# Value projections computed token-major for two heads at once, in a two-layer transformer kernel

**Trace summary.** One profiled execution on the slowest core, in us unless ns is written; L12 is line 12 of the kernel. 1 busy time (PEld: TensorE's weight loads), 2 busy tenths in 40 slices (PEclk: granted clock), 3 DMA queues, 4 the chain that ended last, 5 costly groups with the idle time before them and its releaser, 6 DMA issues. The chain is left out here.

```text
span 1390.3 us, 21029 instructions
## 1 busy us (share of the span) xinstructions
PE 1230.5 (89%) x6466; PEld 983.0 (71%) x6466; DVE 1103.6 (79%) x2420; ACT 862.2 (62%) x1717; POOL 991.3 (71%) x928
## 2 busy tenths in 40 slices
PE   1257987999999999999999999999999999816798
PEld 1236875788777778877777887777788777515688
DVE  5984125788888888888888888888888887597874
ACT  2663223777767677776767777666777776416633
POOL 2564326888888888888888888888888887360464
PEclk9977998999999999999999999999999999957979
DMA  5000000000000000000000000000000000020001
GB/s 177 0 1 1 0 13 0 16 1 16 1 16 16 2 16 1 16 1 17 16 1 16 2 16 1 16 16 1 16 1 16 1 5 1 0 95 1 0 1 61
DMA packets 11677, 20.74 MB, mean 15 GB/s; under 512 B 1329, under 2 KB 7985, under 8 KB 11569
## 3 DMA queue, kind: packets, MB, share of 16 engines
q1 hardware_dynamic: 10992, 17.14, 3.9%
q10 hardware_dynamic: 576, 2.26, 0.4%
HBM read 17.30 MB, written 2.10 MB: 14 GB/s over the span
## 5 line engine op out<-in xcount | busy, mean ns | idle before, releaser
L770 POOL TENSOR_TENSOR a_g<-a_g,a_e 128x128 f32<-128x128 f32 (+7 forms) x256 | 365.3, 1427 | 52.0 <-ACT a_e L649 50.2
L640 ACT ACTIVATE a_g<-a_scores 128x128 f32<-128x128 f32 (+7 forms) x256 | 166.2, 649 | 174.2 <-PE a_scores L79 123.2
L991 PE MATMUL a_bank<-a_wt,a_v 128*128 128x512 f32 (+3 forms) x768 | 266.2, 490 | 2.3 <-DVE a_wt L873 1.3
L649 ACT ACTIVATE a_e<-a_e,a_nmax 128x128 f32<-128x128 f32 (+7 forms) x256 | 197.1, 770 | 88.0 <-DVE a_nmax L834 88.0
L873 DVE COPY a_wt<-a_bank 128x512 f32<-128x512 f32 (+3 forms) x384 | 209.0, 551 | 21.7 <-PE a_bank L974 18.4
L991 PEld LDWEIGHTS a_bank<-a_wt,a_v 128*128 128x128 f32 x768 | 139.6, 191 | 101.2 <-issue 80.8
L824 DVE CUSTOM_DVE_ANT_0 a_e<-a_scores,a_g 128x128 f32<-128x128 f32 (+7 forms) x256 | 190.0, 751 | 10.9 <-POOL a_g L762 6.4
L853 DVE SCALAR_TENSOR_TENSOR a_rot_b<-a_bank,a_bias,a_sin 64x512 f32<-64x512 f32 x256 | 191.9, 750 | 3.7
L974 PE MATMUL a_bank<-ident,a_g 128*128 128x128 f32 x1152 | 184.9, 274 | 6.9 <-DVE a_z_lo L892 3.3
L777 POOL TENSOR_TENSOR a_rot_a<-a_rot_a,a_rot_b 128x512 f32<-128x512 f32 x128 | 164.8, 1287 | 24.4 <-DVE a_rot_b L853 24.4
L762 POOL TENSOR_TENSOR a_g<-a_g,a_tri 128x128 f32<-128x128 f32 x256 | 117.8, 460 | 84.8 <-ACT a_g L640 83.5
(11 more groups left out here) (209 smaller groups left out, 2572.4 us busy)
## 6 DMA issues: line engine op xcount, KB each, us to landing
a_raw<-in_w_qkv SPq DMA_DIRECT2D x16, 385.5 KB, 3.0
acc<-in_x SPq DMA_DIRECT2D x4, 512.0 KB, 12.0
a_raw_o<-in_w_o SPq DMA_DIRECT2D x16, 128.0 KB, 2.9
out<-acc SPq DMA_DIRECT2D x4, 512.0 KB, 2.9
f_idx<-in_idx ACTq DMA_DIRECT2D x2, 688.0 KB, 6.8
f_idx<-in_idx ACTq DMA_DIRECT2D x1, 768.0 KB, 9.8
b_w_in<-in_w_in SPq DMA_DIRECT2D x1, 768.0 KB, 6.9
b_w_raw<-in_w_fc SPq DMA_DIRECT2D x1, 640.0 KB, 3.9
```

The lines of the kernel that those rows point to most:

```text
L640: act.activation(g[:, j % 4, 0:(j + 1) * P], scores[j % 2][:, 0:(j + 1) * P], ACT.Sign).then_inc(sign_done, 1)
L649: act.activation(r, r, ACT.Exp, bias=nmax[:, w.batch, t:t + 1], scale=1.0).then_inc(exp_done, 1)
L770: pool.tensor_tensor(a, a, e[:, t % 4, 0:(t + 1) * P], ALU.mult).then_inc(mult_done, 1)
L991: last = pe.matmul(bank[:, a:CH], v[:, w.batch, k, :], wt[c][:, k, a:CH], start=(k == 0), stop=(k == 4 * c + 3))
```

**Timings so far.**

| what | value |
|---|---|
| median of 3 runs | 1390.38 us |
| the profiled execution's own time | 1392.2 us |
| its span in the profile | 1390.3 us |
| mean granted TensorE clock | 0.95 |
| busy share of the span | PE 89%, VectorE 79%, GpSimd 71%, ScalarE 62% |
| landing of one load of w_qkv (385.5 KB), median | 3.0 us |

**Computes.**

```python
q = jnp.einsum('bpd,hde->bphe', resid_pre, W_Q) + b_Q
k = jnp.einsum('bpd,hde->bphe', resid_pre, W_K) + b_K
v = jnp.einsum('bpd,hde->bphe', resid_pre, W_V) + b_V
q = _apply_rotary(q, cos, sin)
k = _apply_rotary(k, cos, sin)
scores = jnp.einsum('bqhd,bkhd->bhqk', q, k) / ATTN_SCALE
scores = jnp.where(causal, scores, 0)
max_v = jnp.max(jnp.abs(scores), axis=-1, keepdims=True)
sgn = jnp.sign(scores)
attn_w = sgn * jnp.exp(sgn * scores - max_v)
attn = attn_w / (jnp.sum(jnp.abs(attn_w), axis=-1, keepdims=True) + 1e-06)
z = jnp.einsum('bkhd,bhqk->bqhd', v, attn)
out = jnp.einsum('bqhd,hdm->bqm', z, W_O) + b_O
```

**Patch.** Values of two heads at once are projected token-major: 128 tokens of the input are the weights of the systolic array and the two heads' 256 value columns stream through, two token tiles to a bank. Two such jobs a slot replace the two head-major projections, and the two transpose jobs go. The bias becomes a row on all partitions, added by VectorE as it copies the bank to SBUF; the two ScalarE copies of before go. Of the twelve copies of attention weights per unit, two (jobs 6 and 10, 512 columns each) move from VectorE to ScalarE. Values run one slot earlier, so there is a new first slot, ahead of which the first pair's value weights and bias row are loaded. Score tiles in SBUF are packed to their causal sizes, and there are three value buffers in place of two.

```diff
-    JOBS = [... ("tr", 0, 2), ("proj", 1, V0), ("tr", 0, 3),
-            ("out", -1, 0), ("out", -1, 1), ("tr", 0, 4), ("vtr", 1, 0), ("proj", 1, V1),
-            ("tr", 0, 5), ("out", -1, 2), ("tr", 0, 6), ("vtr", 1, 1), ("out", -1, 3),
+    JOBS = [... ("tr", 0, 2), ("val", 0, 0), ("tr", 0, 3),
+            ("out", -1, 0), ("out", -1, 1), ("tr", 0, 4), ("val", 0, 1),
+            ("tr", 0, 5), ("out", -1, 2), ("tr", 0, 6), ("out", -1, 3),
             ("tr", 0, 7)]
...
+        def values_of(slot, k):
+            n = 2 * slot.h + slot.o + 2
+            return n // 2, 2 * (n % 2) + k
...
 sync engine
+            def load_v(p):
+                wait(sp, wvlo_done, p)
+                for i in range(2):
+                    sp.dma_start(raw_v[:, i, :, :].rearrange("p k n -> p (k n)"),
+                                 w_qkv[2 * p + i, :, 2 * MQKV:3 * MQKV]).then_inc(rawv_in, 16)
+                if p == 0:
+                    sp.dma_start(bv_rows, w_qkv[0:H, :, 3 * MQKV + 2],
+                                 allow_slow_non_contiguous=True).then_inc(bv_out, 16)
+                    sp.wait_ge(bv_out, 16)
+                if p >= 2:
+                    sp.wait_ge(v_done, 8 * (p - 1))
+                sp.dma_start(bv[:, p % 2, :], bv_rows[2 * p:2 * p + 2, :].rearrange("h n -> (h n)")
+                             .partition_broadcast(P)).then_inc(bv_in[p % 2], 16)
...
+            load_v(0)
+            slot(Unit(0, -2))
             slot(Unit(0, -1))
...
 ScalarE
-                act.activation(w_hi[:, 2, :, :], raw[:, 2 * MQKV:3 * MQKV]...
+            def values_hi_of(p):
+                act.wait_ge(rawv_in, 32 * (p + 1))
+                if p >= 2:
+                    act.wait_ge(val_done, 8 * (p - 1))
+                act.activation(wv_hi[:, p % 2, :, :, :], raw_v[:, :, :, :].rearrange("p h k n -> p k h n"),
+                               ACT.Copy).then_inc(wvhi_done, 1)
...
-                    act.activation(vt[:, c, :], place(w, "proj", V0 + c)[:, :], ACT.Identity,
-                                   bias=bias[:, 2:3]).then_inc(vt_done, 1)
...
-                    act.activation(v[:, w.batch, 4 * c:4 * c + 4, :], place(w, "vtr", c)...
+                def weights_t(d, job):
...
+                    act.wait_ge(tr_done, w.count(12, job + 1))
+                    if (w + -1).exists():
+                        act.wait_ge(pv_done, (w + -1).count(2, half + 1))
+                    src = place(w, "tr", job)[:, 0:(b - a) * P].rearrange("p (k n) -> p k n", n=P)
+                    act.activation(wt[half][:, a:b, col:col + P], src, ACT.Copy).then_inc(wta_done, 1)
...
-                sign(0, 2); qk_upper(1, 0); sign(0, 3); exp(0, 1); total(0, 0); sign(0, 4)
+                sign(0, 2); qk_upper(1, 0); sign(0, 3); weights_t(-1, 10); exp(0, 1); total(0, 0); sign(0, 4)
...
-                z_upper(-1, 1); sign(0, 6); exp(0, 5); total(0, 3); weights_qk_hi(1); values_t(1, 0)
-                sign(0, 7); exp(0, 6); values(1, 0); qk_upper(1, 2); values_t(1, 1); total(0, 4)
-                sign(1, 0); weights_v_hi(1); values(1, 1); exp(0, 7); total(0, 5); qk_upper(1, 3)
+                z_upper(-1, 1); sign(0, 6); exp(0, 5); total(0, 3); weights_qk_hi(1); weights_values_hi()
+                sign(0, 7); exp(0, 6); qk_upper(1, 2); total(0, 4)
+                sign(1, 0); weights_v_hi(1); exp(0, 7); total(0, 5); weights_t(0, 6); qk_upper(1, 3)
+            values_hi_of(0)
+            slot(Unit(0, -2))
             qk_hi_of(0)
...
 GpSimd
+            def values_lo_of(p):
+                pool.wait_ge(wvhi_done, p + 1)
+                pool.tensor_tensor(wv_lo[:, p % 2, :, :, :], raw_v[:, :, :, :].rearrange("p h k n -> p k h n"),
+                                   wv_hi[:, p % 2, :, :, :].bitcast(F32), ALU.subtract).then_inc(wvlo_done, 1)
...
+            values_lo_of(0)
+            slot(Unit(0, -2))
             qkv_lo_of(0, 2, 1)
...
 VectorE
+                def values(k):
...
+                    dve.wait_ge(val_done, 4 * q + job + 1)
+                    dve.wait_ge(bv_in[q // 2 % 2], 16 * (q // 4 + 1))
+                    if q >= 3:
+                        p, batch = (q - 3) // 2, (q - 3) % 2
+                        dve.wait_ge(pv_done, Unit(2 * p + 1, batch).count(2, 2))
+                    src = place(u, "val", k)[:, :].rearrange("p (t n) -> p t n", t=2)
+                    dve.tensor_tensor(v[q % 3][:, 2 * job:2 * job + 2, :], src,
+                                      bv[:, q // 2 % 2, :].unsqueeze(1).to_broadcast([P, 2, 2 * DH]),
+                                      ALU.add).then_inc(v_done, 1)
...
-                reciprocals(-1, 1); magnitudes(0, 2); weights_t(-1, 10); weights_t(-1, 11)
+                reciprocals(-1, 1); magnitudes(0, 2); weights_t(-1, 11)
...
-                weights_t(0, 3); magnitudes(0, 6); add_out(-1, 0); negate(0, 6); reciprocals(0, 0)
-                add_out(-1, 1); weights_t(0, 4); magnitudes(0, 7); weights_t(0, 5); add_out(-1, 2)
-                weights_t(0, 6); negate(0, 7); add_out(-1, 3)
+                values(0); weights_t(0, 3); magnitudes(0, 6); add_out(-1, 0); negate(0, 6); reciprocals(0, 0)
+                add_out(-1, 1); weights_t(0, 4); magnitudes(0, 7); values(1); weights_t(0, 5); add_out(-1, 2)
+                negate(0, 7); add_out(-1, 3)
...
 TensorE
-                    for k in range(4):
-                        last = pe.transpose(bank[:, k * P:(k + 1) * P], vt[:, c, k * P:(k + 1) * P],
-                                            ident[:, :])
-                    last.then_inc(vtr_done, 1)
+                def values(k):
...
+                    q, job = values_of(u, k)
+                    p, batch = q // 2, q % 2
+                    pe.wait_ge(wvlo_done, p + 1)
+                    bank = take_bank(pe, u, "val", k)
+                    for i in range(2):
+                        r = slice(batch * S + (2 * job + i) * P, batch * S + (2 * job + i + 1) * P)
+                        last = split_products(pe, bank[:, i * 2 * DH:(i + 1) * 2 * DH],
+                                              [(xt_hi[:, kt, r], xt_lo[:, kt, r], wv_hi[:, p % 2, kt, :, :],
+                                                wv_lo[:, p % 2, kt, :, :]) for kt in range(KT)])
+                    last.then_inc(val_done, 1)
...
-                project(1, V0); transposes(0, 3); output(-1, 0); score(0, 7); output(-1, 1)
-                transposes(0, 4); values_transpose(1, 0); project(1, V1); score(1, 0); transposes(0, 5)
-                output(-1, 2); transposes(0, 6); score(1, 1); values_transpose(1, 1); output(-1, 3)
+                values(0); transposes(0, 3); output(-1, 0); score(0, 7); output(-1, 1)
+                transposes(0, 4); values(1); score(1, 0); transposes(0, 5)
+                output(-1, 2); transposes(0, 6); score(1, 1); output(-1, 3)
                 transposes(0, 7)
+            slot(Unit(0, -2))
             slot(Unit(0, -1))
```

More of the change, by code:

```diff
@@ L428, with heads_block @@
 RAW = 3 * KT * DH + 3
-def heads_block(nc, w_qkv, w_o, acc, xt_hi, xt_lo, ident, raw, raw_o, tri, cos, sin,
+def heads_block(nc, w_qkv, w_o, acc, xt_hi, xt_lo, ident, raw, raw_o, tri, cos, sin, bv_rows,
                 raw_in, raw_o_in, tri_in, tables_in):
     QT = S // P
-    K0, Q0, K1, Q1, V0, V1 = range(6)
+    K0, Q0, K1, Q1 = range(4)
     KMAT, QMAT = 0, 1
@@ L450, in heads_block @@
             ("tr", -1, 10), ("tr", -1, 11), ("proj", 1, K1), ("proj", 1, Q1), ("tr", 0, 0),
[L451 to L453 removed]
+            ("pv", -1, 1), ("tr", 0, 1), ("tr", 0, 2), ("val", 0, 0), ("tr", 0, 3),
+            ("out", -1, 0), ("out", -1, 1), ("tr", 0, 4), ("val", 0, 1),
+            ("tr", 0, 5), ("out", -1, 2), ("tr", 0, 6), ("out", -1, 3),
             ("tr", 0, 7)]
@@ L461, in sem @@
             return ctx.enter_context(nc.semaphore(name))
-        w_hi = sb("a_w_hi", [P, 3, KT, DH], F32R)
-        w_lo = sb("a_w_lo", [P, 3, KT, DH], F32R)
+        w_hi = sb("a_w_hi", [P, 2, KT, DH], F32R)
+        w_lo = sb("a_w_lo", [P, 2, KT, DH], F32R)
+        raw_v = sb("a_raw_v", [P, 2, KT, DH])
+        wv_hi = sb("a_wv_hi", [P, 2, KT, 2, DH], F32R)
+        wv_lo = sb("a_wv_lo", [P, 2, KT, 2, DH], F32R)
+        bv = sb("a_bv", [P, 2, 2 * DH])
         wo_hi = sb("a_wo_hi", [P, D], F32R)
@@ L471, in heads_block @@
         qk_lo = sb("a_qk_lo", [P, 2, 2, S], F32R)
[L472 to L475, removed]
+        v = [sb(f"a_v{i}", [P, QT, 2 * DH]) for i in range(3)]
+        e_all = sb("a_e", [P, 26 * P])
+        g_all = sb("a_g", [P, 26 * P])
+        e, g = ([t[:, (5 * i + i * (i - 1) // 2) * P:(5 * (i + 1) + i * (i + 1) // 2) * P] for i in range(4)]
+                for t in (e_all, g_all))
         top = sb("a_top", [P, 2, QT])
@@ L495, in heads_block @@
         qklo_done = sem("a_qklo_done")
-        vt_done = sem("a_vt_done")
-        vtr_done = sem("a_vtr_done")
+        bv_out = sem("a_bv_out")
+        bv_in = [sem("a_bv_in0"), sem("a_bv_in1")]
+        rawv_in = sem("a_rawv_in")
```

(127 more changed lines are left out.)

7 lines of the change are left out of this document (2 added, 5 removed).

**Forecast.** TensorE was taken as the bound, busy 56.97 of 57 us in mid attention block. From 1390 us, 19 us of loop saving came off and 7 us of start (10 less 3) went on: 1378 us, range 1364 to 1394.

**After the run.** Change in run time: +1.2%.

The changed kernel took 1408.17 us (median; 1404.73 to 1409.31) against 1390.33 us before. The ratio is 1.0122, with a 95% interval of 1.0104 to 1.0141: about 17.8 us slower. The profiled execution itself took 1409.31 us, its span is 1407.4 us, so 17.1 us more than the span of before, and the mean granted clock is the same, 0.95.

What follows compares the result with a forecast made beforehand.

Steps and rivals of the forecast that it cites:

- the other engines have to follow: Attention block: VectorE keeps 7 us of room in 57, ScalarE loses four copies and gains two, GpSimd unchanged; 0.6 of 0.7 us arrives.
- strongest rival: ScalarE empties two banks late, TensorE waits each slot, the 0.7 us are lost, first slots cost 15 us: 1405 us; slower 0.17.
- TensorE's saving: Attention block, per slot: TensorE gives up 3.70 us and takes on 3.0 us, 0.7 us less; 22 us over 32 units.
- stays where it was: VectorE in the attention block: trades two copies of 512 columns for two adds of 512, with 7 us of room in 57.
- The start: Start of the attention block: first value weights must land and the bias row needs two transfers in a row; 10 us of delay.
- shorter last slots: End of the attention block: the shorter last slots give back about 3 us of the start's delay.

**Why the prediction was wrong.**

The forecast was 1378 us, faster, on a saving of 0.7 us a unit in TensorE's work, of which 0.6 was to arrive, against a start 7 us dearer on balance. The kernel took 1408.17 us.

**The main cause** is the place of one entry in ScalarE's list. The copy of weight job 6, moved from VectorE to ScalarE, was put behind the unit's last exponential, and that exponential waits for VectorE. In one unit, the copy of a bank that was full at 600.34 us began at 603.26 us; TensorE, which needs that bank at the beginning of the next slot, waited 31.4 us in all, 0.9 us in each of 29 units and 2.0 and 2.9 us in the last two. With that entry alone moved ahead of the exponential, the changed kernel took 1384.68 us, 23.5 us less, and the wait was gone. The copy then fits into time in which ScalarE is idle.

**The step that failed** is "the other engines have to follow", settled by busy time: ScalarE "loses four copies and gains two". It did become less busy (42.82 of 57 us before, 38.45 after), and still delivered late. Busy time says how much an engine can do, not when it reaches an entry. The needed check was the position: what stands ahead of the moved copy in ScalarE's list, what that waits for, and which TensorE job takes the bank next. The prediction named this way as its strongest rival, at 1405 us, but gave slower only 17 chances in 100. That 1405 lies so near the measured time is luck in part: the rival had two banks emptied late and a start of 15 us, the runs show one bank and 9 us. The diff had the list order from which the wait could have been worked out, and the page of the kernel before says that ScalarE's exponentials wait for VectorE's row maximum, 88.0 us in all:

```profile
L649 ACT ACTIVATE a_e<-a_e,a_nmax 128x128 f32<-128x128 f32 (+7 forms) x256 | 197.1, 770 | 88.0 <-DVE a_nmax L834 88.0
```

**TensorE's saving** was right in kind. The new value job took 1.50 us, as forecast. With the copy early (job 6 ahead of the exponential), a unit took 30.01 us in place of 30.52: 0.51 us less, where 0.6 was forecast to arrive and 0.7 was saved. That VectorE's relief does not give it by itself was shown by the kernel before with only the copies moved, job 6 ahead of the exponential, and values projected as before: 1389.33 us, no difference.

**That VectorE "stays where it was"** held for its busy time, but the forecast took the two moved copies as a mere balance for the two new adds. With both copies put back on VectorE and the values left token-major, the kernel took 1397.43 us and a unit 30.38 us: TensorE then waits for VectorE's rotations. That unit is 0.37 us longer than with ScalarE copying early; over four units 1.0 of the 1.34 us of difference arise at one projection that waits for a rotation, and the rest stays open. So TensorE's saving and VectorE's relief are needed together: alone they gave units of 30.38 and 30.53 us against 30.52 before, together 30.01.

**The start** was sized about right, and for the reason given, the bias row's two transfers in a row: 10 us forecast, 9.0 us measured at VectorE's first rotation of keys (208.09 to 217.05) and at its first output add (278.9 to 287.9). With the first value weights and the bias row loaded during the front block, and the copy early, the kernel took 1379.68 us, 5.0 us less than with the early copy alone; the other 4 us go with value jobs ahead of the first key projection, at half the granted clock. Of the 3 us that shorter last slots were to give back the changed kernel shows nothing: its last two units, by the starts of VectorE's rows that write the lower part of the output operand, took 58.41 us (1162.31 to 1220.72) against 56.60 before (1145.02 to 1201.62), with the two longest waits for the late copy in them. With the copy early they took 54.54 us (1140.94 to 1195.48), 2.06 less than before; twice 0.51 of that is the loop's saving, so about 1 us was given back.

The sum as measured: 9.0 us for the start, 9.0 us for the loop, where a wait of 1 us a unit outweighs what TensorE saves, and 0.9 us back at the end make the 17.1 us by which the profiled span grew. The forecast's own path is the kernel with the copy early, where the first rotation was 10.1 us late (218.19): 10.1 us more, 30 units of 0.51 us less and about 1 us back in the last slots give 1384 us, an estimate, against 1384.68 measured. The 6 us from there to the forecast of 1378 are the loop's saving, 15 us and not 19, and 2 of the 3 us of the last slots.

**What to carry to other kernels.**

When work moves to a less busy engine, look up its place in that engine's list: what stands ahead of it, what that entry waits for, and which job needs the result or the buffer next. On a full engine such a wait counts in every round: here one of 0.9 us cost 0.8 us a unit. A change that saves work on the bound engine is tested fairly only after its copies and loads stand where they are ready in time.

**What the runs showed of the hardware.**

- Fetching 8 KB of bias values that lie apart in memory took longer than a load of 385.5 KB (3.1 us, median). DMA view of the kernel after (KB each, us to landing):

```profile
bv_rows<-in_w_qkv SPq DMA_DIRECT2D x1, 8.0 KB, 8.5
```

  Another load of 8.0 KB, of a lookup table, landed after 3.0 us, but loads of 1 to 2 KB in the back block took 6.4 to 6.5 us, so no run shows what the 8.5 us go into. Packets below 512 B rose from 1329 to 3776. The Trainium skill, on its page "DMA: Bandwidth & Descriptors", section "Rules for kernel authors", says that a strided last dimension is cut into one descriptor per element; that row has 16 x 128 = 2048 elements, and the rise in small packets, 2447, has room for all of them.
- A wait of 2.2 us in each unit cost more than itself: with only the copies moved and job 6 late, the granted clock fell to 0.50 (1.2 GHz) behind 20 of 27 such waits and not behind the other seven, and its mean in the loop was 0.96. With waits of 0.9 us the mean was 1.00 (2.4 GHz).
- Idle time can understate a wait of TensorE. With both copies on VectorE, a wait that the view puts at 0.21 us set the next start back by 0.36 us, because a 512-column matmul is shown 0.39 us long and the next one starts 0.23 us behind it where nothing waits.
- At the start of the block, after TensorE had idled 6.74 us, the granted clock was 0.50 (1.2 GHz) from 207.7 to 212.9 us, and 256-column matmuls started 0.21 us apart, against 0.12 us at 1.00 (2.4 GHz) in the loop. So the two value jobs ahead of the first key projection took 5.28 us, where two of them take 3.0 us later. Windows view of the kernel after:

```profile
207.70:212.90 5.20, 5.20 (x24) 5.20 (x25) 0.00 (x0) 0.00 (x0) 1.84 (x2) 0.50 0.11 1
```
